# One core, cross-attention and an eight-expert layer: queries as split products behind the keys, counts amid the last logits, gathers by half rows, main rows first in the last piece

## The chip, the cores and the metric

One core of a Trainium2 chip. The metric is the device time of one execution in microseconds (us); the median over the runs counts. Three runs of the kernel before took 1266.21, 1267.04 and 1268.52 us.

## The reference, cut to what matters

512 tokens (8 batches of 64) of width 512 pass three residual steps, each on a layer-normed input:

```python
x = x + cross_attention(layernorm(x), ctx)   # 16 heads, 1601 keys per batch, masked softmax
x = x + (h @ W_q.T) @ h.T @ h                # h = layernorm(x), per batch, no softmax
logits = layernorm(x) @ gate_w + gate_b      # 8 experts, the 2 best per token, softmax of the two
x = x + sum_e cw[:, e] * (relu(xn @ w1[e] + b1[e]) @ w2[e] + b2[e])      # inner width 2048
```

## The kernel before, in words

The tokens are four tiles of 128 rows (`TT`); the width is four chunks of 128 (`C`). Products that need more than one reduced-precision pass are **split**: an operand is stored as a rounded part `_hi` (type fp32r, made by ACT) and the rest `_lo` (made by DVE or POOL), and TensorE (PE) sums hi·hi, lo·hi and hi·lo: three products for one. `plain` (line 859) uses fp32 operands instead, without parts.

The program is written engine by engine; the order on each queue is the order of the code, and engines meet at counting semaphores.

**The start.** SP loads the key weights and the first context chunk in two halves, then context chunk 1, the tokens (`xin`), the query weights (`qwraw`), context chunks 2 and 3 (each once a buffer of `raw` is free), value weights, the second half of the key weights, the mask, the tokens again into `xs`, and the value bias. The first keys of batch 0 are eight items (`key_item`, 12 products of 400 columns each; items 2k and 2k+1 read context chunk k, the first two items, L946, are written out by hand). ACT drains an item (`key_hi`, L604), DVE takes its low part (`key_lo`, L1336). DVE makes the low parts of chunks 0 and 1 (L1323, L1326), POOL of 2 and 3 (L530). Between them DVE normalises the tokens in place (`statistics`, `norm_weights`, L1296); PE turns them (16 transposes, L955), ACT copies them out as `xnT`; and behind items 4 and 5 PE computes the queries with `plain` (L859): 4 output blocks of 4 products, each of fp32 and 512 columns. Items 6 and 7 follow, and then the scores of batch 0 (L890) and the values (L852). POOL adds the value bias to `xs` (L538) behind chunk 3.

**The eight batches** (47 to 900 us) alternate scores, softmax, values, weighted sums and the next batch's keys.

**The middle** (900 to 960 us). The second residual step works on tiles 0 to 2 (`EARLY` = 3) ahead of tile 3. Its last part: DVE normalises tiles 0 to 2, copies the diagonal blocks of tile 3's scores (`blocks`, L1525), PE forms tile 3's values (`self_values`, L1034), DVE adds and normalises tile 3. For the gate PE turns the tiles, computes logits of tiles 0 to 2 and of tile 3 (`logits`), and counts with small bf16 products how many earlier tokens chose the same expert (`earlier_tokens`, L1082), from `chosen` (L1558), which gives each token a slot. DVE builds one-hot tiles `pick` (L1570), and PE gathers the rows of expert 0 (`gather`, L1096): per tile eight products of 176 columns into two banks, `yb[2]` for chunks 0, 1 and `yb[3]` (`pv`) for chunks 2, 3. ACT and DVE split the gathered rows into `xg` (`gathered`, L591 and L1586), and the first products of expert 0 (`hidden`, L1167 and L1169) begin.

**The experts.** Each has 176 slots, 128 "main" and 48 "tail" rows, and four pieces of 512 inner columns: `hidden` (32 products), then `second` (L1186 to L1190): for each of four chunks three products into `yb[0]` for the main rows and two into `yb[1]` for the tail, whose low parts share a tile. Experts 0 to 6 go out as rows and are fetched back by token (`add_rows`, L1612). The last one is scattered by products instead: `outputs` copies both banks (ACT `y_hi`, DVE `y_lo`), and `last_scatter` (L1150, L1154) multiplies them by the one-hot `put`, per token tile into its own bank (`last_banks`); DVE adds each to `xs` (L1629) and SP stores it.

```python
plain(yb[m_][:], lambda c: qwraw[:, c, m_ * P:(m_ + 1) * P],
      lambda c: xnT[:, c]).then_inc(t_full, 1)
```

## Time and profile before

| what | us |
|---|---|
| runs, median of three | 1267.04 |
| the profiled execution's own time | 1268.82 |
| its span, first to last instruction | 1267.0 |
| PE busy | 1235.8 |
| DVE busy | 841.1 |
| ACT busy | 671.5 |
| POOL busy | 159.6 |

The span is what the rows below are measured in; 1.82 us of the execution's own time lie around it. The mean granted clock is 0.991 of full speed. An "idle before" in brackets behind a row is the time for which that engine stood still before it, with what ended the wait; PE is TensorE's products and PEld its weight loads, which run beside them.

### The profile page before, as it was taken

The numbers are of one execution on the slowest core, as the hardware profiler recorded it, in microseconds if no ns is written. First come the engines' busy times: TensorE is split into PE (matmuls) and PEld (weight loads), VectorE is DVE, ScalarE is ACT, GpSimd is POOL, SyncE is SP. The second block draws the span as 40 slices with busy tenths as digits, with TensorE's granted clock in tenths as the row PEclk, the third lists the DMA queues.
The fourth block names the chain that finished last, engine by engine and source line by source line (L and its number), as shares of the span: only waits on it lengthen the run. The fifth ranks groups of instructions, "written<-read, shape, count | busy, mean of one in ns | idle before, by whom it ended". The sixth has DMA issues, their size and how long they took to land.

```text
span 1267.0 us, 22208 instructions
## 1 busy us (share of the span) xinstructions
PE 1235.8 (98%) x8493; PEld 1152.3 (91%) x8493; DVE 841.1 (66%) x2206; ACT 671.5 (53%) x1195; POOL 159.6 (13%) x86
## 2 busy tenths in 40 slices
PE   6999999999999999999999999999989999999997
PEld 5799999999999999999999999999778888988886
DVE  4565666565665656656566665776768788877877
ACT  5345534644554563554455355454543776767673
POOL 2203100400310130040013004000013000000012
PEclk9999999999999999999999999999988999999999
DMA  9001300220220031022003002200316777667663
GB/s 334 28 1 49 121 1 1 89 81 1 89 81 1 1 101 69 1 89 80 2 18 119 34 1 89 94 2 1 110 68 227 253 241 261 236 241 256 229 221 119
DMA packets 61570, 127.97 MB, mean 101 GB/s; under 512 B 3660, under 2 KB 21208, under 8 KB 61352
## 3 DMA queue, kind: packets, MB, share of 16 engines
q1 hardware_dynamic: 59304, 120.02, 27.5%
q0 software_dynamic: 2176, 6.72, 1.6%
q8 instruction: 61, 1.00, 0.3%
q14 instruction: 29, 0.24, 0.1%
HBM read 121.06 MB, written 14.32 MB: 107 GB/s over the span
## 4 chain that ended last, share of the span: by engine, by line
PE 92%; DVE 3%; ACT 2%; DMA 1%; issue 1%; POOL 0%; SPq 0%; POOLq 0%; DVEq 0%
PE ptp L852 24%; PE work L852 21%; PE work L1167 8%; PE pv L997 7%; PE ptp L981 7%; PE work L890 6%; PE work L1169 3%; PE ptp L1186 2%; PE ptp L1189 2%; PE ptp L1187 2%; PE ptp L1188 2%; PE ptp L1190 2%; DMA raw<-in_ctxT 1%; PE work L859 1%; DVE pt L1424 1%; PE ptp L859 1%
## 5 line engine op out<-in xcount | busy, mean ns | idle before, releaser
L852 PE MATMUL ptp<-vw_hi,cx_hi 128*128 128x256 f32 x832 | 241.8, 291 | 0.0
L852 PE MATMUL ptp<-vw_hi,cx_lo 128*128 128x256 f32 x832 | 235.4, 283 | 0.0
L852 PE MATMUL ptp<-vw_lo,cx_hi 128*128 128x256 f32 x832 | 235.4, 283 | 0.0
L530 POOL TENSOR_TENSOR cx_lo<-raw,cx_hi 128x1664 fp32r<-128x1664 f32 x30 | 113.7, 3790 | 667.3 <-ACT cx_hi L591 667.3
L852 PE MATMUL work<-cx_hi,kw_hi 128*128 128x400 f32 (+1 forms) x504 | 175.0, 347 | 1.8 <-POOL cx_lo L530 1.7
L852 PEld LDWEIGHTS ptp<-vw_hi,cx_hi 128*128 128x128 f32 x832 | 159.3, 192 | 17.0 <-issue 17.0
L852 PE MATMUL work<-cx_hi,kw_lo 128*128 128x400 f32 (+1 forms) x504 | 173.8, 345 | 0.0
L852 PE MATMUL work<-cx_lo,kw_hi 128*128 128x400 f32 (+1 forms) x504 | 173.4, 344 | 0.0
L1424 DVE TENSOR_TENSOR pt<-ptp,pt 128x512 fp32r<-128x512 f32 (+1 forms) x224 | 141.3, 650 | 34.3 <-ACT pt L591 30.8
L1336 DVE SCALAR_TENSOR_TENSOR kk_lo<-work,biasT,kk_hi 128x400 fp32r<-128x400 f32 (+1 forms) x128 | 79.0, 633 | 122.5 <-ACT kk_hi L604 122.0
L852 PEld LDWEIGHTS ptp<-vw_lo,cx_hi 128*128 128x128 f32 x832 | 159.3, 191 | 0.0
L852 PEld LDWEIGHTS ptp<-vw_hi,cx_lo 128*128 128x128 f32 x832 | 159.3, 191 | 0.0
L591 ACT ACTIVATE pt<-ptp 128x512 fp32r<-128x512 f32 (+1 forms) x224 | 125.1, 567 | 49.2 <-PE ptp L981 46.0
L1167 PE MATMUL work<-xg,w_hi 128*128 128x352 f32 x512 | 145.5, 359 | 4.1 <-issue 1.9
L997 PE MATMUL pv<-pt,vv 128*128 128x256 f32 x806 | 146.2, 303 | 3.1 <-DVE pt L1424 3.1
L604 ACT ACTIVATE kk_hi<-work,biasT 128x400 fp32r<-128x400 f32 (+1 forms) x128 | 74.5, 596 | 130.6 <-PE work L852 128.2
L665 ACT ACTIVATE pr<-pr,nmx 128x1602 f32<-128x1602 f32 x64 | 104.6, 1634 | 70.2 <-DVE nmx L1417 70.2
L1393 DVE TENSOR_TENSOR vv<-ptp,vv 128x256 fp32r<-128x256 f32 (+1 forms) x112 | 45.4, 405 | 141.4 <-ACT vv L591 141.0
L1409 DVE CUSTOM_DVE_ANT_0 pr<-work,negmask 128x400 f32<-128x400 f32 (+1 forms) x256 | 133.6, 569 | 0.5
L618 ACT ACTIVATE vv<-ptp 128x256 fp32r<-128x256 f32 (+1 forms) x112 | 40.7, 364 | 170.5 <-PE ptp L852 170.3
L1169 PE MATMUL work<-xg,w_lo 128*128 128x176 f32 x512 | 126.1, 246 | 0.0
L981 PE MATMUL ptp<-ident,pr 128*128 128x128 f32 x832 | 124.6, 272 | 0.5 <-issue 0.5
(274 smaller groups left out, 2374.6 us busy)
## 6 DMA issues: line engine op xcount, KB each, us to landing
w1raw<-in_w SPq DMA_DIRECT2D x32, 1024.0 KB, 5.1
w2raw<-in_w SPq DMA_DIRECT2D x32, 1024.0 KB, 6.9
raw<-in_ctxT SPq DMA_DIRECT2D x31, 832.0 KB, 6.5
pr<-in_mask SPq DMA_DIRECT2D x8, 800.5 KB, 4.6
xrow<-x_rows SPq DMA_DIRECT2D x7, 256.0 KB, 6.0
y_rows<-y_out_rows POOLq DMA_DIRECT2D x7, 256.0 KB, 2.4
xin<-in_x SPq DMA_DIRECT2D x1, 1024.0 KB, 9.8
qwraw<-in_qwT SPq DMA_DIRECT2D x1, 1024.0 KB, 11.9
```

What stands on the lines that cost most here:

```text
L530: pool.tensor_tensor(cx[1][:, :, sl], raw[:, k % 2], cx[0][:, :, sl].bitcast(F32), ALU.subtract).then_inc(c_lo, 1)
L591: act.activation(dst, src, ACT.Copy).then_inc(signal, 1)
L665: act.activation(row, row, ACT.Exp, bias=nmx[:, r:r + 1], accum_out=total).then_inc(exp_done, 1)
L852: last = pe.matmul(dst, lhs(i, c), rhs(j, c), start=(c == 0 and (i, j) == (0, 0)), stop=(c == n - 1 and (i, j) == (1, 0)))
L890: ins = pe.matmul(wide(work[bank_of(last, both[rt])], k), qbd[i][rows, cc, :], kk[j][rows, cc, keys(k)], start=(i, j) == (0, 0), stop=(i, ...
L981: ins = pe.transpose(ptp[j % PTD][:, (2 * n + rt) * P:(2 * n + rt + 1) * P], pr[:, (2 * g + rt) % 4, (first + n) * P:(first + n + 1) * P], ...
L997: ins = pe.matmul(sums[:, rt * 2 * P:(rt + 1) * 2 * P], vv[:, kt, g % 2, rt].rearrange("p a d -> p (a d)"), pt[:, j % PTD, n, rt].rearrang ...
L1167: pe.matmul(work[f][:, 0:2 * SLOTS], w1s[0][:, s, c, f * P:(f + 1) * P], xg[:, c].rearrange("p i n -> p (i n)"), start=c == 0, stop=False)
L1169: last = pe.matmul(work[f][:, 0:SLOTS], w1s[1][:, s, c, f * P:(f + 1) * P], xg[:, c, 0], start=False, stop=c == C - 1)
L1336: dve.scalar_tensor_tensor(out=kk[1][:, m, sl], in0=wide(work[bank], k), scalar=biasT[:, col:col + 1], in1=kk[0][:, m, sl].bitcast(F32), o ...
L1409: dve.tensor_tensor_reduce(pr[:, a % 4, sl], wide(bank, k), negmask[:, sl], SCALE, LOWEST, ALU.add, ALU.max, smx[:, a, k:k + 1]).then_inc( ...
L1424: dve.tensor_tensor(pt[:, j % PTD, 0:n, :, 1, :], ptp[j % PTD][:, 0:n * 2 * P].rearrange("p (n r d) -> p n r d", n=n, r=2), pt[:, j % PTD, ...
```

## The change

- **Start.** `x` is loaded once, into `xs`. The query weights are loaded behind context chunk 3. The key weights' second half waits until the first half's parts are made. The value bias is loaded when PE has turned the tokens, and POOL adds it in batch 4.
- The two first key items are interleaved by half of the rows and by pass.
- DVE makes the low parts of all four chunks of batch 0; within the normalisation, while the root is computed on ACT, it does the low parts of items 0 and 1 and of chunk 2 (`meanwhile`). ACT writes the normalised tokens into `hn` (scale and bias per row).
- Items 4 and 5 stand ahead of the transposes, items 6 and 7 behind them, and the queries last, as split products: `qw_hi`/`qw_lo` and `xnT` hi/lo, 48 products of 512 columns in place of 16 of fp32. `qw_lo` lies where `qwraw` lay.
- **Middle.** `blocks` for tile 3 stands ahead of the third tile's normalisation. Tile 3's logits are two pieces around the counts. `gather(0)`, then the second counts, `gather(1)`, then tiles 2 and 3 by half rows. `hidden` waits for each half of the gathered rows at the product that reads it. DVE makes the low part of the first `w2` piece ahead of the gathered rows.
- **End.** In the last expert's last piece the 12 main products stand ahead of the 8 tail products (`last_second`), ACT copies the main bank when those 12 are done, and `last_scatter` takes main rows of tiles 0 to 2 first, then the tail of tiles 0 and 1, then the rest.

The diff, cut to its core:

```diff
@@ sync
-            sp.dma_start(xin[:], x.rearrange("(t p) d -> p t d", p=P)).then_inc(ld_x, 16)
-            sp.dma_start(qwraw[:], qwT.rearrange("(c p) n -> p c n", p=P)).then_inc(ld_qw, 16)
+            sp.dma_start(xs[:], x.rearrange("(t p) d -> p t d", p=P)).then_inc(ld_x, 16)
             load_chunk(0, 2)
             load_chunk(0, 3)
+            sp.dma_start(qwraw[:], qwT.rearrange("(c p) n -> p c n", p=P)).then_inc(ld_qw, 16)
...
-            sp.dma_start(xs[:], x.rearrange("(t p) d -> p t d", p=P)).then_inc(ld2[0], 16)
+            sp.wait_ge(t_full, C + 1)
             sp.dma_start(vb, v_b.broadcast_to([P, D])).then_inc(ld2[0], 16)
@@ gpsimd
-            pool.wait_ge(c_lo, 2)
-            for k in range(2, NKC):
-                ctx_lo(0, k)
-            pool.wait_ge(ld2[0], 32)
-            for t in range(TT):
-                pool.tensor_tensor(xs[:, t], xs[:, t], vb, ALU.add).then_inc(vb_done, 1)
+            pool.wait_ge(c_lo, NKC)
             for b in range(1, B):
                 for k in range(NKC):
                     ctx_lo(b, k)
+                if b == B // 2:
...
+                        pool.tensor_tensor(xs[:, t], xs[:, t], vb, ALU.add).then_inc(vb_done, 1)
@@ scalar
+            ctx_hi(0, 2)
             root(1, range(TT))
-            ctx_hi(0, 2)
             first_keys(range(2, 4))
+            ctx_hi(0, 3)
+            act.wait_ge(ln_scale, 1)
+            for t in range(TT):
+                act.activation(hn[:, t], xs[:, t], ACT.Identity, bias=stat[:, 52 + t:53 + t],
+                               scale=stat[:, 32 + t:33 + t]).then_inc(ln1, 1)
+            first_keys(range(4, 6))
+            act.wait_ge(ld_qw, 16)
+            copy(qw_hi[:], qwraw[:], q_hi)
             for c in range(C):
                 act.wait_ge(t_full, c + 2)
-                copy(xnT[:, c], yb[c][:], t_out)
+                copy(xnT[0][:, c], yb[c][:], t_out)
+            first_keys(range(6, FIRST_K))
...
+                if isinstance(o, int) and o == 0:
+                    act.wait_ge(last_main, 1)
@@ tensor
+            for j in range(4, 6):
+                pe.wait_ge(w_free, j - 3)
+                key_item(0, 0, j, work[j % 4])
             pe.wait_ge(ln1, TT)
...
-            for m_ in range(C):
-                plain(yb[m_][:], lambda c: qwraw[:, c, m_ * P:(m_ + 1) * P],
-                      lambda c: xnT[:, c]).then_inc(t_full, 1)
             for j in range(6, FIRST_K):
                 pe.wait_ge(w_free, j - 3)
                 key_item(0, 0, j, work[j % 4])
+            Q_READY = {(0, 0): [(q_hi, 1), (t_out, C + 1)], (1, 0): [(q_lo, 1)], (0, 1): [(xt_lo, C)]}
...
+            for m_ in range(1, C):
+                products(yb[m_][:], lambda i, c: qw[i][:, c, m_ * P:(m_ + 1) * P],
+                         lambda i, c: xnT[i][:, c]).then_inc(t_full, 1)
...
+            last_logits(range(0, 2))
             pe.wait_ge(chosen_done, 1)
             earlier_tokens(range(EARLY), work[1])
+            last_logits(range(2, C)).then_inc(m_full, 1)
             gather(0)
-            gather(1)
             pe.wait_ge(chosen_done, 2)
             earlier_tokens(range(EARLY, TT), work[2])
-            gather(2)
-            gather(3)
+            gather(1)
+            for cs in (range(0, 2), range(2, C)):
+                gather(2, cs)
+                gather(3, cs)
...
+                for t in range(TT - 1):
+                    rows(t, 0)
                 pe.wait_ge(y_lo, ST)
+                rows(0, 1).then_inc(y_put, 1)
+                rows(1, 1).then_inc(y_put, 1)
+                rows(TT - 1, 0)
+                for t in range(2, TT):
+                    rows(t, 1).then_inc(y_put, 1)
...
+            def last_second():
+                s, n, p = (NP - 1) % 2, LASTE, NP - 1
...
+                    for lhs, w in ((slice(0, P), 0), (slice(0, P), 1), (LO_MAIN, 0)):
+                        last = pe.matmul(yb[0][:], hs[:, s, f, lhs], w2s[w][:, s, f], start=False,
+                                         stop=(f == FC - 1 and lhs == LO_MAIN))
+                last.then_inc(last_main, 1)
...
-                if p == 0:
-                    pe.wait_ge(xg_lo, 2 * (n + 1))
...
+                        if p == 0 and f == 0 and c % 2 == 0:
+                            pe.wait_ge(xg_lo, 2 * n + c // 2 + 1)
@@ vector
+            norm_weights(1, range(TT), (0, 1))
+            dve.scalar_tensor_tensor(out=stat[:, 52:52 + TT], in0=mv[:, :, 0], scalar=-1.0, in1=stat[:, 32:32 + TT],
+                                     op0=ALU.mult, op1=ALU.mult).then_inc(ln_scale, 1)
...
-            layer_norm(xs, hn, ln2, 4, range(EARLY))
+            norm_weights(4, range(EARLY))
+            for t in range(EARLY - 1):
+                normed(xs, hn, ln2, t)
             blocks(EARLY, yb[1])
+            normed(xs, hn, ln2, EARLY - 1)
...
+            w2_part(0, 0)
             gathered(0)
```

Three places in the order of the instructions. First DVE from the tokens' statistics on to the first low parts of keys, ahead of the queries; `kk_lo` is an item's low part, `cx_lo` a chunk's. Before:

```order
L1326 TENSOR_TENSOR cx_lo<-raw,cx_hi 128x4x416 [waits context_hi]
L1274 BN_STATS stat<-xin 128x6 [waits x_loaded]
L1284 TENSOR_SCALAR stat<-stat 128x4 [waits vector_step]
L1286 RECIPROCAL stat<-stat 128x4 [waits root_ready]
L1296 TENSOR_SCALAR xin<-xin,stat 128x512 [waits vector_step]
L1336 SCALAR_TENSOR_TENSOR kk_lo<-work,biasT,kk_hi 128x400 [waits keys_values_hi] x6
```

and with the change:

```order
L1344 TENSOR_SCALAR stat<-stat 128x4 [waits vector_step]
L1379 SCALAR_TENSOR_TENSOR kk_lo<-work,biasT,kk_hi 128x400 [waits keys_values_hi] x2
L1400 TENSOR_TENSOR cx_lo<-raw,cx_hi 128x4x416 [waits context_hi]
L1350 RECIPROCAL stat<-stat 128x4 [waits root_ready]
L1411 SCALAR_TENSOR_TENSOR stat<-stat 128x4 [waits vector_step]
L1379 SCALAR_TENSOR_TENSOR kk_lo<-work,biasT,kk_hi 128x400 [waits keys_values_hi] x2
L1400 TENSOR_TENSOR cx_lo<-raw,cx_hi 128x4x416 [waits context_hi]
L1379 SCALAR_TENSOR_TENSOR kk_lo<-work,biasT,kk_hi 128x400 [waits keys_values_hi] x2
L1556 TENSOR_TENSOR qw_lo<-qwraw,qw_hi 128x2048 [waits q_weight_hi]
```

Chunk 2's low part has come from POOL's queue to DVE's, ahead of the reciprocal, and the four normalising passes over the tokens have left DVE.

Second PE from the transposes of tile 3 to the first gather (`work3<-ident,hn` turns tile 3, `ptp1<-gw,hT` are its logits). Before:

```order
L904 MATMUL work3<-ident,hn 128x128 x4
L859 MATMUL ptp1<-gw,hT 128x8 x4
L1082 MATMUL work1<-chosen,before 128x8
L1082 MATMUL work1<-chosen,ones16 128x8
L1082 MATMUL work1<-chosen,before 128x8
L1082 MATMUL work1<-chosen,ones16 128x8 x2
L1082 MATMUL work1<-chosen,before 128x8
L1096 MATMUL ptp2<-pick,xn_hi 128x176
```

and with the change:

```order
L922 MATMUL work3<-ident,hn 128x128 x4
L1129 MATMUL ptp1<-gw,hT 128x8 x2
L1108 MATMUL work1<-chosen,before 128x8
L1108 MATMUL work1<-chosen,ones16 128x8
L1108 MATMUL work1<-chosen,before 128x8
L1108 MATMUL work1<-chosen,ones16 128x8 x2
L1108 MATMUL work1<-chosen,before 128x8
L1129 MATMUL ptp1<-gw,hT 128x8 x2
L1122 MATMUL ptp2<-pick,xn_hi 128x176
```

The counts of tiles 0 to 2 have moved ahead of two of the four logit products of tile 3.

Third PE at the very end, the last scatter (`ptp2`, `pv`, `work0`, `work1` are the banks of token tiles 0 to 3). Before:

```order
L1150 MATMUL ptp2<-y_hi,put 128x512
L1150 MATMUL pv<-y_hi,put 128x512
L1150 MATMUL work0<-y_hi,put 128x512
L1150 MATMUL work1<-y_hi,put 128x512
L1150 MATMUL ptp2<-y_lo,put 128x512
L1150 MATMUL pv<-y_lo,put 128x512
L1150 MATMUL work0<-y_lo,put 128x512
L1150 MATMUL work1<-y_lo,put 128x512
L1154 MATMUL ptp2<-y_hi,put 128x512
```

and with the change:

```order
L1184 MATMUL ptp2<-y_hi,put 128x512
L1184 MATMUL ptp2<-y_lo,put 128x512
L1184 MATMUL pv<-y_hi,put 128x512
L1184 MATMUL pv<-y_lo,put 128x512
L1184 MATMUL work0<-y_hi,put 128x512
L1184 MATMUL work0<-y_lo,put 128x512
L1184 MATMUL ptp2<-y_hi,put 128x512
```

The last row of each is the first product of the tail rows: the main rows of the fourth tile (`work1`) have moved behind the tail rows of tiles 0 and 1, so six products, not eight, stand ahead of it.

## Rows read from the trace of the kernel before

**Rows 1.** Parts 1 and 4 of the page: busy time; the chain.

```profile
PE 1235.8 (98%) x8493; PEld 1152.3 (91%) x8493; DVE 841.1 (66%) x2206; ACT 671.5 (53%) x1195; POOL 159.6 (13%) x86
...
PE 92%; DVE 3%; ACT 2%; DMA 1%; issue 1%; POOL 0%; SPq 0%; POOLq 0%; DVEq 0%
```

**Rows 2.** Windows: stretch, length, busy and count by engine, granted clock, DMA share, GB/s.

```profile
19.60:24.40 4.80, 2.05 (x17) 1.76 (x17) 3.24 (x7) 3.66 (x7) 3.85 (x1) 1.00 1.07 407
...
47.10:850.00 802.90, 799.65 (x5938) 769.29 (x5938) 495.79 (x1432) 398.71 (x729) 106.12 (x28) 1.00 0.14 48
...
941.20:958.20 17.00, 14.51 (x75) 14.32 (x75) 11.67 (x55) 6.15 (x9) 6.66 (x5) 0.50 0.14 54
```

**Rows 3.** Timeline of the start: start, duration, engine, line, operation, count, idle before.

```profile
12.57 1.89 DVE L1326 TENSOR_TENSOR cx_lo<-raw,cx_hi 128x1664 fp32r<-128x1664 f32 x1 [1.91 <-ACT cx_hi L591]
...
17.30 0.17 DVE L1284 TENSOR_SCALAR stat<-stat 128x4 f32<-128x4 f32 x1
...
18.63 1.60 ACT L591 ACTIVATE cx_hi<-raw 128x1664 fp32r<-128x1664 f32 x1 [0.92 <-DMA raw<-in_ctxT]
...
20.73 1.53 PE L955 MATMUL ptp<-ident,xin 128*128 128x128 f32 x12 [1.05 <-DVE xin L1296]
...
24.40 0.42 PE L852 MATMUL work<-cx_hi,kw_hi 128*128 128x400 f32 x1 [1.71 <-POOL cx_lo L530]
...
28.88 10.46 PE L859 MATMUL ptp<-xnT,qwraw 128*128 128x512 f32 x24
...
32.70 7.01 POOL L538 TENSOR_TENSOR xs<-xs,hn 128x512 f32<-128x512 f32 x4
...
47.09 0.45 PE L890 MATMUL work<-kk_hi,qbd_hi 64*128 64x400 f32 x2
...
48.52 0.45 PE L890 MATMUL work<-kk_hi,qbd_hi 64*128 64x400 f32 x2 [0.62 <-DVE kk_lo L1336]
```

**Rows 4.** Groups by form, DVE and ACT, 0 to 48 us: count, busy us, mean ns, idle.

```profile
L1336 DVE SCALAR_TENSOR_TENSOR kk_lo<-work,biasT,kk_hi 128x400 fp32r<-128x400 f32 x6 | 3.5, 628 | 6.2 <-ACT kk_hi L604 6.2
...
L655 ACT ACTIVATE qT<-ptp,biasT 128x512 f32<-128x512 f32 x3 | 2.1, 687 | 5.6 <-PE ptp L859 5.6
...
L591 ACT ACTIVATE kw_hi<-kwraw 128x512 fp32r<-128x512 f32 x2 | 1.3, 629 | 2.2 <-DMA kwraw<-in_kwT 2.2
```

**Rows 5.** Timeline of the middle, 933 to 972 us.

```profile
933.51 0.47 DVE L1525 COPY pre<-ptp 64x64 f32<-64x64 f32 x2
...
934.03 1.77 PE L1034 MATMUL ptp<-hn,pre 128*128 128x512 f32 x2 [0.94 <-DVE pre L1525]
...
942.46 0.18 DVE L1558 TENSOR_TENSOR chosen<-best 128x24 bf16<-128x24 f32 x1
...
944.64 0.49 PE L1096 MATMUL ptp<-pick,xn_hi 128*128 128x176 f32 x1 [0.71 <-DVE pick L1570]
...
951.80 0.31 PE L1111 MATMUL ptp<-chosen,ones 128*128 128x8 bf16 x4
...
953.20 0.63 PE L1167 MATMUL work<-xg,w_hi 128*128 128x352 f32 x1 [1.09 <-DVE xg L1586]
...
971.72 0.40 PE L1167 MATMUL work<-xg,w_hi 128*128 128x352 f32 x1 [0.90 <-DVE hf L1666]
```

**Rows 6.** Timeline of the end, from 1247 us.

```profile
1247.04 0.43 PE L1186 MATMUL ptp<-w_hi,h 128*128 128x512 f32 x1
...
1249.63 5.51 DVE L1612 SCALAR_TENSOR_TENSOR xs<-got_rows,wk,xs 128x512 f32<-128x512 f32 x8
...
1255.94 0.39 PE L1190 MATMUL ptp<-w_lo,h 128*128 128x512 f32 x1
...
1256.36 1.09 ACT L591 ACTIVATE y_hi<-ptp 128x512 fp32r<-128x512 f32 x2 [7.10 <-PE ptp L1190]
...
1257.11 0.48 PE L1150 MATMUL ptp<-y_hi,put 128*128 128x512 f32 x1 [0.78 <-ACT y_hi L591]
...
1259.79 0.75 DVE L1629 SCALAR_TENSOR_TENSOR xs<-ptp,cw,xs 128x512 f32<-128x512 f32 x1 [1.43 <-PE ptp L1154]
```

More of the change, by code:

```diff
@@ L631, in _ @@
             act.wait_ge(ld_kw0, 16)
-            copy(kw[0][:, FIRST_C, first], kwraw[:, FIRST_C, first], kw0_hi)
+            copy(kw[0][:, FIRST_C, first], kwraw[:, FIRST_C], kw0_hi)
             act.wait_ge(ld_c0, 16)
@@ L635, in _ @@
             act.wait_ge(ld_kw[0], 16)
-            copy(kw[0][:, REST_C, first], kwraw[:, REST_C, first], w_hi)
+            copy(kw[0][:, REST_C, first], kwraw[:, REST_C], w_hi)
             act.wait_ge(ld_raw[0], 16)
@@ L777, in outputs @@
                 for i in range(ST):
+                    if i and isinstance(o, int) and o == 0:
+                        act.wait_ge(p2_used, NP * (e + 1))
                     copy(ys[0][:, i], yb[i][:], y_hi)
@@ L967, in _ @@
                 key_item(0, 0, j, work[j % 4])
+            Q_READY = {(0, 0): [(q_hi, 1), (t_out, C + 1)], (1, 0): [(q_lo, 1)], (0, 1): [(xt_lo, C)]}
+            pe.wait_ge(xt_lo, 1)
+            for i, j in Q_READY:
+                for ready, n in Q_READY[i, j]:
+                    pe.wait_ge(ready, n)
+                for c in range(C):
+                    last = pe.matmul(yb[0][:], qw[i][:, c, 0:P], xnT[j][:, c], start=(c == 0 and (i, j) == (0, 0)),
+                                     stop=(c == C - 1 and (i, j) == (0, 1)))
+            last.then_inc(t_full, 1)
+            for m_ in range(1, C):
+                products(yb[m_][:], lambda i, c: qw[i][:, c, m_ * P:(m_ + 1) * P],
+                         lambda i, c: xnT[i][:, c]).then_inc(t_full, 1)
             pe.wait_ge(w_lo, 3)
@@ L1084, in earlier_tokens, with gather @@
                 last.then_inc(m_full, 1)
-            def gather(t):
+            def gather(t, cs=range(C)):
                 if t < EARLY:
@@ L1092, in gather @@
                 pe.wait_ge(pick_done, t + 1)
-                for c in range(C):
+                for c in cs:
                     dst = yb[2 + c // 2][:, (c % 2) * SLOTS:(c % 2 + 1) * SLOTS]
@@ L1099, in gather, with last_logits @@
                         last.then_inc(xg_full, 1)
+            def last_logits(cs):
+                for c in cs:
+                    last = pe.matmul(yb[1][:, EARLY * E:TT * E], hT[:, c, EARLY * P:T], gw[:, c],
+                                     start=(c == 0), stop=(c == C - 1))
+                return last
+            pe.wait_ge(m_out, copied(f"turn1_{EARLY}"))
+            last_logits(range(0, 2))
             pe.wait_ge(zeroed, 7)
@@ L1229, in expert @@
                         biases(range(0, 2))
-                    second(ph, e, p)
+                    if last and not ph and p == NP - 1:
+                        last_second()
+                    else:
+                        second(ph, e, p)
                     if p == 0 and isinstance(n, int) and n == 0:
@@ L1284, in norm_weights @@
                 dve.tensor_scalar(v, mv[:, ts[0]:ts[-1] + 1, 1], EPS, None, ALU.add).then_inc(var_done, 1)
+                for j in meanwhile:
+                    first_key(j)
+                if meanwhile:
+                    first_ctx_lo(2)
                 dve.wait_ge(root_done, o)
@@ L1309, in convert_mask, with key_lo @@
                                   ALU.is_gt, ALU.mult).then_inc(mask_done, 1)
+            def key_lo(h, j, bank):
+                k, m = j // 2, j % 2
+                sl = keys(k)
+                col = C + 2 * h + m
+                dve.scalar_tensor_tensor(out=kk[1][:, m, sl], in0=wide(work[bank], k),
+                                         scalar=biasT[:, col:col + 1], in1=kk[0][:, m, sl].bitcast(F32),
+                                         op0=ALU.add, op1=ALU.subtract).then_inc(w_free, 1)
             def weight_lo(i, w, whole):
```

141 lines of the change are left out of this document (78 added, 63 removed).

## The prediction

> **What bounds the kernel now.** I read the page first: TensorE (PE) is busy for 1235.8 of 1267.0 us and 92% of the chain that ended last is its work [rows 1]. A change pays only where PE stands still, where its work shrinks, or at the ends. The list of PE's idle stretches then shows where it stands: at the start, in the middle before the first expert, at the end. In the batches there is next to nothing: 3.25 us in 803 [rows 2]. The change touches those three places, so I read the timeline of each [rows 3, 5, 6]; the reader should look at the bracket behind a row, which names the wait that ended last.
>
> **The start.** Before, PE waits 1.05 us for the normalised tokens and 1.71 us for chunk 2's low part, made on POOL [rows 3]; the 16 fp32 query products begin at 28.88, two key items follow, and the scores begin at 47.09. The second score pair waits another 0.62 us for the last key's low part.
>
> With the change, step by step, on DVE. The statistics end where they do now, at 17.30 + 0.17 = 17.47. Then two low parts of keys at 0.63 [rows 4] and chunk 2's low part at 1.89 (the price of chunk 1's [rows 3]), with gaps: 20.7. That needs ACT's rounded part of chunk 2, for which ACT waited on the load until 18.63 [rows 3]. The 1 MB of query weights now stand behind it; at some 400 GB/s [rows 2] that is 2.6 us, so chunk 2 lands near 16 and is rounded (1.60) by 17.6. PE, done with items 2 and 3 at 19.7 (20.73 − 1.05), restarts at 20.8 instead of 24.40.
>
> From there PE has no gap by this count. Items 4 and 5 cost 28.88 − 24.40 = 4.48, to 25.3. The transposes cost 2.0 (20.73 to 22.70), to 27.3. Items 6 and 7 cost again 4.45, to 31.7. The queries: 48 split products of 512 columns. Split products of that width start (1255.94 − 1247.04)/39 = 0.228 us apart [rows 6], so 48 are 10.9, to 42.6, and the scores begin near 42.85, **4.25 earlier**. Their second pair no longer waits (the keys' low parts are done by 34): 0.62 more. **Start: −4.9 us.**
>
> What must hide beside PE: the normalisation on ACT, four passes at 0.63 (a copy of that size) to 0.69 (with a bias, from PSUM) [rows 4], begins when DVE's scale is ready, at 21.9 (20.7 and seven small steps of 0.17 [rows 3]), and ends at 24.4 to 24.7, before PE wants it at 25.3; without that cover each late microsecond is one of PE's. Behind items 4 and 5 ACT copies the query weights (1.60·2048/1664 = 2.0, to 27.9) and the turned tokens (four of 0.6, to 30.3); DVE takes the weights' low part (1.89·2048/1664 = 2.3, to 30.2) and the tokens' (four of 0.7 to 0.8, scaled from 0.63 for 400 columns, to 33.0 to 33.4). The third query pass reads the last of these and starts at 31.7 + 8·0.228 = 33.5. The margin is 0.1 to 0.5. Behind PE's queries DVE still does the value weights' and the key weights' low parts and the query blocks; behind the second query block's copy (31.7 + 24·0.228 + 0.69 = 37.9) they need some 3 to 4 us and end near 41.5, 1 before PE asks.
>
> The query products also shrink. 16 fp32 products took 47.09 − 28.88 − 4.48 = 13.7 us, 0.86 each or 3.8 of the split ones. The Trainium skill ("FP8 and Floating Point Precision", section TensorE Precision Notes) states four passes for full FP32; by that, three passes would cost 13.7·3/4 = 10.3 instead of my 10.9 and the prediction would be 0.6 us lower. I keep the row for products of the same type.
>
> Moved to batch 4: POOL's four additions, 7.01 us [rows 3]. There 28 POOL subtractions (106 us) run beside batches in which PE loses 3.25 in all [rows 2]; in proportion 7 us cost 0.2. I take 0; the upper bound, if DVE stood still for all of it and nothing covered that, is 7.0. SP now waits for the transposes (27.3) before the value bias, and batch 1's chunks stand behind that wait; before, chunk (1, 0) waited for chunk 2's low part to 24.3, and nobody reads it for half a batch. Nothing.
>
> **The middle.** Three terms. (1) The blocks of tile 3 are copied one normalising pass earlier, some 0.4; PE waited 0.94 for them [rows 5]. Bounds 0 and 0.5. (2) `chosen` is ready at 942.64, but the counts stand behind all of tile 3's logits, and the first gather waits 0.71 for the one-hot tile [rows 5]. Counting between the logits brings the one-hot tile 0.75 earlier, and the second half of the logits fills the wait; the gather starts 0.6 earlier beyond term 1, at 943.65 instead of 944.64. (3) Gathering the halves apart lets ACT and DVE split the first half while PE gathers the second. Then the first expert's products no longer wait 1.09 [rows 5] but some 0.15, for the second half. The gathers take 951.80 − 944.64 = 7.16 as now, to 950.8, the totals 0.3 more; the first half is complete a quarter of that earlier, at 949.0, and ACT's copy is done by 949.8. DVE must do the moved `w2` low part (2.3) before its own; its small steps end near 948, so that is 950.3, and PE wants the result at 951.1. Sum 0.4 + 0.6 + 0.9: products at 951.3 instead of 953.20. **Middle: −1.9.** In every later expert PE issues one more wait per piece 0; bounds 0 to 0.05 us for each of 7, taken as 0, since its queue then holds products.
>
> **The end.** The last `second` piece begins at 1255.94 − 19·0.228 = 1251.6; its 12 main products end near 1254.5, where ACT copies the bank (half of 1.09 [rows 6]). DVE is in the added rows until 1249.63 + 5.51 = 1255.14 and makes the main low part by 1255.8. So six scatter products follow the last tail product at once, at 1256.17, instead of 1257.11. ACT's copy of the tail is now its first behind the products, 1256.36 to 1256.9; DVE follows to 1257.7, PE at 1257.9 with two products, and the first addition starts at 1258.65 instead of 1259.79 [rows 6]. The four additions stay one behind another, as do the stores. **End: −1.15** (bounds 0.6 and 1.3: the tail chain ACT, DVE, PE alone, or a shorter handover).
>
> **Sum.** 4.9 + 1.9 + 1.15 = 7.95. The span of 1267.0 becomes 1259.05, and the profiled execution's 1268.82 becomes 1260.9. That execution lies 1.78 above the median of the runs, 1267.04; from the median I predict **1259.1 us**.
>
> **The rivals.**
> - *The start is starved* (0.15). ACT and DVE hand over some dozen times between 15 and 34 us, with margins of 0.1 to 0.9. If chunk 2 lands no earlier than before, its low part ends at 22.3 and 1.55 of the gain goes: 1260.6. For: DMA is saturated there (1.07) [rows 2]. Against: less stands ahead of it.
> - *The middle's gain is taken back* (0.10). At 971.72 PE waits 0.90 for DVE's hidden sum [rows 5]; if DVE gets there no earlier, all 1.9 go: 1261.0. Against: DVE's work ahead of that wait moves with PE, and loses 2.3 us by the moved `w2` part.
> - *The end does not move* (0.06). If the copies and additions alone set it: 1260.2.
> - *Slower, by the clock* (0.03). PE's granted clock was at half (1.2 GHz) from 941.2 to 958.2, with PE busy 14.51 of 17.00, behind waits of under a microsecond; yet at full from 19.6 to 24.4 with PE busy only 2.05 of 4.80 [rows 2]. If it fell in the new wait from 19.7 to 20.8 and stayed at half through keys and queries, their 21.8 us would double: 1259.1 + 21.8 = 1280.9. It decides against the change beyond 16 us at half clock. The Trainium skill ("TensorE: Matmul & The Clock Gate", section HAM oscillation) says that a PE that waits between bursts falls to half clock; the 4.80 us above do not show it.
> - The low stretch in the middle can also begin or end elsewhere; a shift of 3 us at half clock is 1.5 us of time, either way.
>
> **How the numbers follow.** Forecast 0.66, rivals 0.15, 0.10, 0.06 and 0.03. Low end: start 5.5, middle 2.2, end 1.3 and 1.5 of clock make 10.5, so 1256.5; high end: starved start and middle without its third term, 1261.5, and 1 us of clock or POOL. Range **1256.5 to 1262.5**. A measurement tells 0.2%, 2.5 us, from no change. Every case but the clock, and two or three together with a bad clock, lies beyond that: faster 0.92, same 0.05, slower 0.03.
>
> **What would show it.** Right: the scores begin near 42.9 with no PE wait above 0.3 between 21 and 42; the query products 0.23 apart; the first gather about 1.0 and the first expert product 1.9 earlier against the tokens' last residual; six scatter products directly behind the tail. Wrong: a PE wait in front of the transposes or the third query pass (ACT or DVE late), a wait on DVE for the gathered rows, or a batch 4 longer than its neighbours.

## The result, and the profile after

The changed kernel took 1256.8 us, the median of four runs (1255.62 to 1258.19); the kernel before took 1266.62 beside it. The ratio is 0.9917, with a 95% interval of 0.990 to 0.9935. From the 1267.04 of the prediction that is 10.5 less (8.2 to 12.7); forecast were 7.95 less, 1259.1. Measured again (e9) it took 1256.88, ratio 0.9926 (0.9914 to 0.9939), 9.4 less. So the direction was right, and the gain was 1.5 to 2.5 larger than the sum, though the interval of the second measurement (7.7 to 10.9 less) still holds the forecast's 7.95. Both times lie at the low edge of the stated range, 1256.5.

The profiled executions lie further apart than the medians: spans of 1253.9 and 1267.0, 13.1. The one of before lies 1.78 above its median, that of the changed kernel is the fastest of its four. Hence the tables below compare stretches, and several profiles where there are some.

The page of the changed kernel, its parts 1 and 4 (against [rows 1]):

```profile
PE 1229.8 (98%) x8509; PEld 1154.5 (92%) x8509; DVE 845.3 (67%) x2210; ACT 676.1 (54%) x1200; POOL 149.1 (12%) x84
...
PE 89%; DVE 5%; ACT 2%; DMA 2%; POOL 1%; issue 1%; SPq 0%; ACTq 0%; DVEq 0%
```

PE's work shrank by 6.0 us and its idle time by 7.1 (31.2 to 24.1). Busy time by stretch:

```profile
19.00:19.74 0.74, 0.03 (x2) 0.03 (x1) 0.71 (x3) 0.68 (x2) 0.00 (x0) 1.00 0.95 321
19.74:42.00 22.26, 22.26 (x118) 20.06 (x120) 17.09 (x28) 15.47 (x20) 0.00 (x0) 1.00 0.63 212
42.00:850.00 808.00, 805.02 (x5979) 774.66 (x5978) 500.63 (x1447) 403.16 (x738) 111.16 (x32) 1.00 0.14 48
934.80:948.10 13.30, 12.58 (x61) 12.31 (x62) 10.26 (x37) 3.87 (x7) 6.89 (x4) 0.50 0.11 41
```

(The columns are those of [rows 2].) From 19.74 to 42 PE is busy without a break. POOL's 111.16 now include the four additions; PE still loses only 2.98 us in 808. The granted clock is at half in one stretch of at least 13.3 us, where before it was in one of 17.00 [rows 2] and a short one ahead of it.

**The start**, timeline (against [rows 3]):

```profile
16.02 1.60 ACT L599 ACTIVATE cx_hi<-raw 128x1664 fp32r<-128x1664 f32 x1 [0.49 <-DMA raw<-in_ctxT]
16.63 1.17 DVE L1379 SCALAR_TENSOR_TENSOR kk_lo<-work,biasT,kk_hi 128x400 fp32r<-128x400 f32 x2
17.71 1.88 DVE L1400 TENSOR_TENSOR cx_lo<-raw,cx_hi 128x1664 fp32r<-128x1664 f32 x1
19.74 0.42 PE L870 MATMUL work<-cx_hi,kw_hi 128*128 128x400 f32 x1 [0.71 <-DVE cx_lo L1400]
21.04 2.92 ACT L656 ACTIVATE hn<-xs,stat 128x512 f32<-128x512 f32 x4
...
26.85 2.29 DVE L1556 TENSOR_TENSOR qw_lo<-qwraw,qw_hi 128x2048 fp32r<-128x2048 f32 x1 [1.17 <-ACT qw_hi L599]
...
32.20 0.62 PE L989 MATMUL ptp<-xnT_lo,qw_hi 128*128 128x512 f32 x2
...
41.36 0.45 PE L908 MATMUL work<-kk_hi,qbd_hi 64*128 64x400 f32 x2
```

The steps come in the order and with the durations of the prediction; chunk 2 is rounded at 16.02 instead of 18.63, PE restarts at 19.74, the third query pass (32.20) has no wait, and the scores begin at 41.36, not 47.09. The second score pair no longer waits.

**The middle**: DVE's one-hot tile and PE's gather.

```profile
934.62 1.00 PE L1129 MATMUL ptp<-gw,hT 128*128 128x8 f32 x4
935.66 0.18 DVE L1650 SCALAR_TENSOR_TENSOR place<-work,chosen 128x24 f32<-128x24 f32 x1 [0.74 <-PE ptp L1129]
...
936.34 0.48 PE L1122 MATMUL ptp<-pick,xn_hi 128*128 128x176 f32 x1 [0.72 <-DVE pick L1655]
...
943.66 0.64 PE L1224 MATMUL work<-xg,w_hi 128*128 128x352 f32 x1
```

The gather waits 0.72, as it did before (0.71 [rows 5]): DVE's `place` stood still until PE had done the last logits, though the counts stand ahead of those logits on PE. The first expert's products, which waited 1.09 [rows 5], start at once.

**A later expert**, where nothing was forecast. The kernel before, first products of the third expert (timeline):

```profile
1028.71 0.53 DVE L1586 TENSOR_TENSOR xg<-ptp,xg 128x352 fp32r<-128x352 f32 x1
1029.16 0.52 DVE L1586 TENSOR_TENSOR xg<-pv,xg 128x352 fp32r<-128x352 f32 x1
...
1029.39 0.39 PE L1190 MATMUL ptp<-w_lo,h 128*128 128x512 f32 x1
1029.80 0.42 PE L1167 MATMUL work<-xg,w_hi 128*128 128x352 f32 x1
```

and the changed kernel:

```profile
1018.19 0.52 DVE L1671 TENSOR_TENSOR xg<-ptp,xg 128x352 fp32r<-128x352 f32 x1
1018.63 0.51 DVE L1671 TENSOR_TENSOR xg<-pv,xg 128x352 fp32r<-128x352 f32 x1
1018.72 0.40 PE L1247 MATMUL ptp<-w_lo,h 128*128 128x512 f32 x1
1018.95 0.33 PE L1224 MATMUL work<-xg,w_hi 128*128 128x352 f32 x1
```

DVE splits the gathered rows in two halves, 0.45 apart. Before, PE's next start stood 0.41 behind the last `second` product (the others stand 0.23 apart), 0.12 behind the end of the second half. With the change it stands 0.23 behind: only the first half had to be there. The step from 0.41 to 0.23 is too short for a bracket, so no list of waits shows it; the period of an expert does, six times 37.06 to 37.08 before, and 36.86, 36.80 and four times 36.79 after. From the second expert's first product to the eighth's that is 222.4 before and 220.8 after.

**The end** (against [rows 6]):

```profile
1242.20 0.60 ACT L599 ACTIVATE y_hi<-ptp 128x512 fp32r<-128x512 f32 x1 [5.28 <-PE ptp L1206]
...
1242.90 0.69 DVE L1705 TENSOR_TENSOR y_lo<-ptp,y_hi 128x512 fp32r<-128x512 f32 x1
...
1243.59 0.39 PE L1211 MATMUL ptp<-w_lo,h 128*128 128x512 f32 x1
1243.82 0.40 PE L1184 MATMUL ptp<-y_hi,put 128*128 128x512 f32 x1
1244.02 0.60 ACT L599 ACTIVATE y_hi<-ptp 128x512 fp32r<-128x512 f32 x1 [1.22 <-PE ptp L1211]
...
1246.23 0.75 DVE L1714 SCALAR_TENSOR_TENSOR xs<-ptp,cw,xs 128x512 f32<-128x512 f32 x1 [0.89 <-PE ptp L1184]
```

The scatter follows the last tail product directly (1243.59, 1243.82), and the first output addition starts 2.64 behind that product, where it was 3.85 (1259.79 − 1255.94 [rows 6]): 1.21 earlier.

The two profiled executions, stretch by stretch:

| stretch, up to | forecast | profiled pair |
|---|---|---|
| second pair of scores, batch 0, to the first values | −4.9 | −6.6 |
| first products of expert 0 | −1.9 | −2.9 |
| last piece of expert 7 | 0 | −2.8 |
| first output addition | −1.15 | −1.2 |

They add up to 13.5; the stores behind the additions took 0.4 longer. Two of these steps hold more than the change. Up to the first products of expert 0 the clock was at 0.50 for 15.4 us before (934.4 to 937.8, 941.2 to 953.2) and for 9.0 after (934.65 to 943.66); half of the difference, 3.2, is an upper estimate of what that gave to the −2.9. And of the −2.8, the six periods give 1.6, the one from the first expert to the second 1.1; that one lies anywhere from 37.3 to 39.8 in the profiles below.

### The profile page after: what moved, and what is told of

Same layout as the page of the kernel before. It is cut to its first block, busy times and chain, and to the rows that moved or that the text cites. A ratio compares the mean times of both kernels' runs of the same rounds, so it can differ in the third digit from the quotient of the medians.

```text
span 1253.9 us, 22256 instructions
## 1 busy us (share of the span) xinstructions
PE 1229.8 (98%) x8509; PEld 1154.5 (92%) x8509; DVE 845.3 (67%) x2210; ACT 676.1 (54%) x1200; POOL 149.1 (12%) x84
## 4 chain that ended last, share of the span: by engine, by line
PE 89%; DVE 5%; ACT 2%; DMA 2%; POOL 1%; issue 1%; SPq 0%; ACTq 0%; DVEq 0%
PE ptp L870 25%; PE work L870 21%; PE pv L1024 7%; PE work L1224 7%; PE ptp L1008 7%; PE work L908 6%; PE work L1226 3%; PE ptp L1243 2%; PE ptp L1246 2%; PE ptp L1244 2%; PE ptp L1245 2%; PE ptp L1247 2%; PE work L877 1%; DVE pt L1498 1%; POOL x_rows L580 1%; ACT pt L599 1%
## 5 line engine op out<-in xcount | busy, mean ns | idle before, releaser
L538 POOL TENSOR_TENSOR cx_lo<-raw,cx_hi 128x1664 fp32r<-128x1664 f32 x28 | 106.2, 3791 | 670.1 <-ACT cx_hi L599 670.1
```

The source lines that it names most:

```text
L538: pool.tensor_tensor(cx[1][:, :, sl], raw[:, k % 2], cx[0][:, :, sl].bitcast(F32), ALU.subtract).then_inc(c_lo, 1)
```

## The experiments

The times of before beside the runs were 1265.87 (e1 to e4), 1266.97 (e5 to e8) and 1265.69 (e9 to e12).

**e1: the start alone**, on the kernel before.

```diff
-            sp.dma_start(xin[:], x.rearrange("(t p) d -> p t d", p=P)).then_inc(ld_x, 16)
-            sp.dma_start(qwraw[:], qwT.rearrange("(c p) n -> p c n", p=P)).then_inc(ld_qw, 16)
+            sp.dma_start(xs[:], x.rearrange("(t p) d -> p t d", p=P)).then_inc(ld_x, 16)
...
-                plain(yb[m_][:], lambda c: qwraw[:, c, m_ * P:(m_ + 1) * P],
-                      lambda c: xnT[:, c]).then_inc(t_full, 1)
+                products(yb[m_][:], lambda i, c: qw[i][:, c, m_ * P:(m_ + 1) * P],
+                         lambda i, c: xnT[i][:, c]).then_inc(t_full, 1)
```

> The kernel before with the start of the change alone (split queries behind the keys, chunks 2 and 3 rounded earlier, POOL's additions in batch 4). The prediction's step: the scores begin 4.25 earlier and their second pair saves another 0.62, 4.9 in all, so the time is 1262.1. Theory: the 6.6 that the changed kernel's trace shows at the scores is 5.6 to 6 of the change and up to 1 of loads that happened to land earlier in that execution; so 1261.0 to 1262.1 by the median. Rival: all 6.6 belong to the change, because less stands ahead of chunks 1 and 2 in the queue: 1260.4 and chunk 1 rounded on ACT near 10.2 rather than 10.95. Batch 4 with POOL's four additions takes as long as its neighbours within 0.1 by theory; a standing DVE would add up to 7.

1261.52, ratio 0.9965 (0.9951 to 0.9978): 4.4 less (2.8 to 6.2). PE restarts at 20.61, the scores at 42.44, chunk 1 is rounded at 11.07:

```profile
20.61 0.42 PE L865 MATMUL work<-cx_hi,kw_hi 128*128 128x400 f32 x1 [0.36 <-DVE cx_lo L1362]
...
42.44 0.45 PE L903 MATMUL work<-kk_hi,qbd_hi 64*128 64x400 f32 x2
```

Both are within 0.5 of the forecast's 20.8 and 42.85, and chunk 1 comes no earlier than in the kernel before (10.95). So the start's 6.6 in the profiled pair holds about a microsecond of luck with the loads. Over all profiles: with the old start (before, e2, e3, e4) the scores begin at 46.19 to 47.09, mean 46.76; with the new one (nine profiles, without e8) at 40.83 to 43.47, mean 41.96. That is 4.8 against the forecast's 4.25. From there to the first values it is 2.18 or 2.19 with the old start and 1.29 or 1.30 with the new one, so the second pair gives 0.9 more, not the 0.62 of its bracket: 5.7 in all. Batch 4 takes 109.20 in the changed kernel (423.51 to 532.71), like its neighbours; POOL's additions take 5.04 there, not 7.01, and cost nothing that can be seen:

```profile
456.05 5.04 POOL L549 TENSOR_TENSOR xs<-xs,hn 128x512 f32<-128x512 f32 x4
```

**e2: the waits by halves alone**, on the kernel before.

```diff
-                if p == 0:
-                    pe.wait_ge(xg_lo, 2 * (n + 1))
...
+                        if p == 0 and f == 0 and c % 2 == 0:
+                            pe.wait_ge(xg_lo, 2 * n + c // 2 + 1)
```

> The kernel before with one edit: a piece 0 of an expert waits for each half of its gathered rows where it first reads it, not for both ahead of its first product. The prediction priced this in the later experts at nothing (a wait more to issue, 0 to 0.05 each). Theory: in the kernel before, the first products of each later expert wait for DVE's second low part, and with the edit for the first only; that is 0.45 to 1.0 for the second expert and 0.29 for each of the six behind it, and 0.4 to 0.6 for the first expert: 2.6 to 3.3 in all, so 1263.7 to 1264.4. Rival 1: the 0.29 come from the rest of the change (layout of the loop's code, DVE and ACT in another phase), and this edit gives 0.4 to 0.6 for the first expert alone: 1266.5. Rival 2: the wait moves to the second half, 0 in all: 1267.

1263.31, ratio 0.9984 (0.9975 to 0.9993): 2.0 less (0.9 to 3.2), by the medians 2.6. Two lines, which were costed at nothing for seven experts, give about half of what the start gives. A later expert takes 36.79 to 36.84. And the first expert:

```profile
948.12 0.53 DVE L1586 TENSOR_TENSOR xg<-ptp,xg 128x352 fp32r<-128x352 f32 x1 [1.40 <-ACT xg L591]
948.79 0.63 PE L1167 MATMUL work<-xg,w_hi 128*128 128x352 f32 x1 [0.24 <-DVE xg L1586]
948.98 0.53 DVE L1586 TENSOR_TENSOR xg<-pv,xg 128x352 fp32r<-128x352 f32 x1 [0.33 <-ACT xg L591]
```

PE starts before DVE has begun the second half, and waits 0.24 instead of 1.09, although the rows are gathered whole here.

**e3: the middle without the waits by halves**, on the kernel before.

```diff
+            last_logits(range(2, C)).then_inc(m_full, 1)
...
+            for cs in (range(0, 2), range(2, C)):
+                gather(2, cs)
+                gather(3, cs)
...
+            w2_part(0, 0)
             gathered(0)
```

> The kernel before with the middle's moves (blocks a pass earlier, counts amid tile 3's logits, the gather of tiles 2 and 3 by halves, the w2 low part ahead), but with one wait for both halves of the gathered rows. The prediction's terms without the third are 0.4 + 0.6 = 1.0, so 1266.0. Theory: the blocks' term holds (0.4 to 0.6), the counts' term does not, since the one-hot tile waits for all of tile 3's logits by the order in which the counter is raised (0.1 to 0.4), and the gathered rows come 0.2 to 0.4 earlier; 0.7 to 1.4 in all, 1265.6 to 1266.3. What TensorE's clock does in the stretch from 930 to 960 can shift this by 1.5 to 3 either way. Rival: the moved w2 part makes DVE late for the gathered rows: a wait above 1.09 ahead of the first expert's products, 0 to +1, 1267 to 1268.

1265.36, ratio 0.9994 (0.9985 to 1.0003): 0.8 less, not told from nothing. Term (1) shows in part. e2, with the old order, and this run, both with the clock at 1.00 there:

```profile
930.72 1.16 PE L859 MATMUL ptp<-gT,hT 128*128 128x128 f32 x8 [0.69 <-ACT gT L591]
...
937.84 0.64 PE L904 MATMUL work<-ident,hn 128*128 128x128 f32 x4
```

```profile
931.49 1.16 PE L859 MATMUL ptp<-gT,hT 128*128 128x128 f32 x8 [0.69 <-ACT gT L591]
...
933.20 1.35 DVE L1305 TENSOR_SCALAR hn<-xs,stat 128x512 f32<-128x512 f32 x1
...
938.51 0.64 PE L904 MATMUL work<-ident,hn 128*128 128x128 f32 x4
```

Behind the products of `gT` (tile 3's scores) its values start after 1.73, in e2 after 2.11: 0.38 earlier. But the third normalising pass, now behind the blocks and beside POOL's subtraction for `xn_lo`, takes 1.35 instead of 0.54, and PE turns tile 3 after 7.02 instead of 7.12: 0.10 is left of the term. (That POOL causes the longer pass was not tested by itself.) The gather still waits 0.71, and the first expert's products wait as long as before:

```profile
951.15 0.63 PE L1176 MATMUL work<-xg,w_hi 128*128 128x352 f32 x1 [1.09 <-DVE xg L1598]
```

**e4: the end alone**, on the kernel before.

```diff
+                    if last and not ph and p == NP - 1:
+                        last_second()
+                    else:
+                        second(ph, e, p)
```

> The kernel before with the end of the change alone (main rows of the last piece summed ahead of the tail rows, and scattered while the tail is copied). Prediction and theory agree: the first output addition starts 1.15 to 1.3 earlier behind the last product, 1265.8. Rival: the additions are bound by DVE's added rows and the stores, so the end does not move: 1267.0. Which: six scatter products directly behind the last tail product, or a wait of 0.78 there as before.

1265.40, ratio 0.9994 (0.9985 to 1.0003). The time alone does not tell 1.15 from nothing; the trace does, against the 3.85 of the kernel before: no wait behind the last tail product, and the first addition at 1258.97, 2.64 behind that product, as in the changed kernel.

```profile
1256.33 0.39 PE L1180 MATMUL ptp<-w_lo,h 128*128 128x512 f32 x1
1256.56 0.40 PE L1153 MATMUL ptp<-y_hi,put 128*128 128x512 f32 x1
```

**e5: the changed kernel without the waits by halves** (the diff of e2 backwards).

> The changed kernel with one wait for both halves of the gathered rows ahead of an expert's first product again. Theory: the changed kernel's gain beyond the prediction lies in these waits, so this kernel is 2 to 3 slower than the changed one, near 1259 to 1260 by the median, and its later experts again take 37.07 each instead of 36.79; the wait ahead of the first expert's products is back (0.8 to 1.1), although the gather still goes by halves. Rival: the excess comes from elsewhere; then 1257 to 1257.5, and 36.79 for an expert.

1259.89, ratio 0.9942 (0.9929 to 0.9956), against 0.9917 and 0.9926 of the change: 2.0 to 3.2 slower. That is the forecast's 1259.1, near enough. The first expert waits its 1.09 again, behind a gather by halves; a later one has its wait back and takes 37.13 to 37.20:

```profile
946.61 0.63 PE L1224 MATMUL work<-xg,w_hi 128*128 128x352 f32 x1 [1.09 <-DVE xg L1671]
...
1020.91 0.39 PE L1247 MATMUL ptp<-w_lo,h 128*128 128x512 f32 x1
1021.49 0.42 PE L1224 MATMUL work<-xg,w_hi 128*128 128x352 f32 x1 [0.20 <-DVE xg L1671]
```

**e6: the counts first.** In the list by which the middle's counter is read, two names change places; the counter itself was already raised by the counts first.

```diff
-           "own3", "turn1_0", "turn1_1", "turn1_2", "logits0", "turn1_3", "logits1", "earlier0", "earlier1", "total", "places", "weights",
+           "own3", "turn1_0", "turn1_1", "turn1_2", "logits0", "turn1_3", "earlier0", "logits1", "earlier1", "total", "places", "weights",
```

> The changed kernel with two names exchanged in the list by which the middle's PSUM counter is read, so that the one-hot tile of the first three tiles waits for the counts alone and not for the rest of tile 3's logits too. Theory: the gather's wait of 0.72 falls to 0 to 0.15 and the time by 0.5 to 0.7, which the medians can hardly tell (1256.1). Rival: the one-hot tile is late for another reason (DVE's residual of tile 3, 0.68, stands ahead of it), and the wait stays above 0.4.

1255.49 (1255.04 to 1255.74), ratio 0.9910 (0.9895 to 0.9925). It was run twice more (e10, e11): 1255.25 and, one run, 1254.83.

**e9: the changed kernel once more**, unedited.

> The changed kernel once more, unedited, for a second profile and on the same chip as the two that follow. Theory: the time is 1256.5 to 1257.5 again; the scores begin within 1 of 41.36, since only the loads' landing differs; the later experts take 36.79 each again; the stretch at 0.50 of TensorE's clock may begin and end elsewhere. Rival: the 36.79 or the start's 6.6 were that execution's luck, and 37.07 or a start of 4.3 to 4.9 shows here.

1256.88. Here the scores begin at 43.47, 2.1 later than in the first profile (the second half of context chunk 0 is rounded at 9.38 instead of 7.95, chunk 1 at 11.60 instead of 10.20, chunk 2 at 17.63 instead of 16.02), and the later experts take 36.79 to 36.85 each again. The spread of the start belongs to the loads; the expert's period hardly spreads.

**e10: the counts first, beside e9 on one chip.**

> The kernel with the counts first once more, against the changed kernel on the same chip. Theory: 0.5 to 1.3 faster than the changed kernel (its gather's wait of 0.72 is gone). Rival: the difference of the medians seen before was the spread of the runs: 0 to 0.3.

1255.25 against 1256.88, ratios 0.9916 (0.9903 to 0.9929) and 0.9926. The timeline:

```profile
935.31 1.00 PE L1129 MATMUL ptp<-gw,hT 128*128 128x8 f32 x4
935.52 0.17 DVE L1650 SCALAR_TENSOR_TENSOR place<-work,chosen 128x24 f32<-128x24 f32 x1
...
936.19 0.48 PE L1122 MATMUL ptp<-pick,xn_hi 128*128 128x176 f32 x1
```

`place` starts while PE is in the second half of the logits, and the gather has no bracket: the 0.72 are gone. From the first of tile 3's logits to the gather it is 1.92 here, 1.89 in e6, e11 and e12, and 2.75 to 2.77 in the changed kernel, e3, e5, e8 and e9: 0.85 earlier. In three comparisons (one with the single run of e11) this version is 1.3 to 2 below the changed kernel; the intervals of the ratios overlap, so what goes beyond 0.85 may be spread. It is the fastest version that was run.

**e11: the same kernel, one execution** (its label speaks of another edit; the kernel is that of e6).

> The kernel with the counts first, for a third profile of it: where the stretch at 0.50 of TensorE's clock begins and ends, and whether PE still goes from the counts to the gather without a wait. Theory: no wait above 0.15 there. Rival: a wait of 0.3 or more.

No wait ahead of the gather. The clock's stretch at 0.50 runs from about 932.4 to 945.9.

**e12: the counts first, tiles 2 and 3 gathered by whole rows.**

```diff
-            for cs in (range(0, 2), range(2, C)):
-                gather(2, cs)
-                gather(3, cs)
+            gather(2)
+            gather(3)
```

> The kernel with the counts first, but tiles 2 and 3 gathered by whole rows as before, so that of the middle's third term only the waits by halves are left. The prediction gave the gather by halves 0.9 together with the wait that it lets PE skip. Theory: the waits by halves do nearly all of it; PE waits 0 to 0.3 ahead of the first expert's products, and the time is 0 to 0.4 above the kernel with the counts first. Rival: the copies of the first half need the gather by halves, and PE waits 0.5 to 0.9 there.

1255.61 against e10's 1255.25, not told apart. The first expert waits 0.24 instead of nothing, and its first product starts 7.71 behind the gather's first, as in e2; with both edits it is 7.32, with neither, or with the gather by halves alone (e3, e5), 8.56. So the waits by halves are worth 0.85, and the gather by halves 0.39 more once they are there.

```profile
943.78 0.63 PE L1223 MATMUL work<-xg,w_hi 128*128 128x352 f32 x1 [0.24 <-DVE xg L1670]
```

**e8: the query load ahead of chunk 2 again**, on the changed kernel.

```diff
+            sp.dma_start(qwraw[:], qwT.rearrange("(c p) n -> p c n", p=P)).then_inc(ld_qw, 16)
             load_chunk(0, 2)
             load_chunk(0, 3)
-            sp.dma_start(qwraw[:], qwT.rearrange("(c p) n -> p c n", p=P)).then_inc(ld_qw, 16)
```

> The changed kernel with the query weights' load (1 MB) ahead of chunk 2 again, as in the kernel before. Theory: chunk 2 lands 2 to 2.7 later, its low part ends near 22, and PE's wait there grows from 0.71 to 2.5 to 3.3, so the time grows by 1.8 to 2.6: 1258.6 to 1259.4. Rival: DVE's key lows set the end of that wait, or the load is spread over the queue so that chunk 2 loses little: 1256.8 to 1257.5.

1258.06, ratio 0.9935 (0.9921 to 0.9948); 1.2 above the change by the medians. Chunk 2 is rounded at 18.14 and PE waits 2.22:

```profile
18.14 1.60 ACT L599 ACTIVATE cx_hi<-raw 128x1664 fp32r<-128x1664 f32 x1 [2.05 <-DMA raw<-in_ctxT]
...
21.81 0.42 PE L870 MATMUL work<-cx_hi,kw_hi 128*128 128x400 f32 x1 [2.22 <-DVE cx_lo L1400]
```

The wait alone proves little: the scores begin at 43.41 here, but at 43.47 in e9, which has the change's order. The distance from chunk 1's rounding to chunk 2's is steadier: 7.68 here, 7.66 to 7.68 in the four profiles with the old start, 4.91 to 6.37 (mean 5.7) in the nine with the new one. So the order of the loads brings chunk 2 about 1.9 earlier. Against the mean of those nine (41.96) the scores are 1.5 late, close to the 1.55 of the rival "the start is starved"; the time, 1.2 by the medians, lies below the 1.8 to 2.6 expected, and the intervals of the ratios overlap.

**e7: filled waits.** The kernel of e6, with products of the identity with itself in front of four waits.

```diff
+            fill(yb[1], 5)
             pe.wait_ge(m_out, copied("q1"))
             self_scores(EARLY, yb[1])
+            fill(work[3], 4)
...
+            fill(work[2], 5)
             pe.wait_ge(m_out, copied(f"turn1_{EARLY}"))
             last_logits(range(0, 2))
+            fill(work[2], 2)
```

> The kernel with the counts first, and 16 products of the identity with itself (fp32, 128 columns, into banks that nobody reads then) in front of four waits of the middle, which they fill (0.69, 0.57, 0.69 and 0.28 in the changed kernel). The stretch at 0.50 of TensorE's clock cost some 6.7 in the changed kernel (13.3 at half) and up to 10 in the kernel before. Theory: the clock falls because PE waited and worked little from 924 to 936; with the waits filled it falls later or not at all: 0 to 6 faster than the kernel without the fill. Rival: the eight-column products of the logits (24 in 2.8) are what counts, or the phase alone; then the clock falls as before and the fill costs 0 to 0.4.

1256.61, ratio 0.9927 (0.9913 to 0.9940): no gain over e6. The trace shows a gain made and lost. Busy time by stretch, and PE's next wait:

```profile
937.90:944.60 6.70, 6.58 (x33) 6.49 (x33) 6.19 (x12) 1.33 (x3) 5.57 (x2) 0.50 0.12 43
948.00:961.90 13.90, 11.59 (x68) 10.31 (x67) 11.13 (x28) 4.54 (x10) 4.07 (x4) 0.99 0.61 209
961.90:965.30 3.40, 3.40 (x16) 3.40 (x16) 2.21 (x8) 2.26 (x2) 0.00 (x0) 0.53 1.04 393
```

```profile
954.38 0.69 DVE L1729 TENSOR_TENSOR xs<-xs,ptp 128x512 f32<-128x512 f32 x1 [2.34 <-PE pv L1265]
...
960.47 0.40 PE L1232 MATMUL work<-xg,w_hi 128*128 128x352 f32 x1 [2.31 <-DVE hf L1759]
```

The clock fell at 937.9 and rose at 944.6, 6.7 us at half instead of 13.5 to 17 in e6, e10, e11 and e12, and PE stood 3.0 ahead of the changed kernel at 948 (0.5 of it from the start). Then it waited 2.31 for DVE's hidden sums, where the changed kernel waits 0.88; the clock fell again, and 0.9 was left at 981. DVE was late because it had itself stood 2.34, until 954.38, for the bias products of PE, and then made two low parts of 2.29 ahead of those sums. Why the bias products reached it so late is open: PE starts them at 952.50, 1.88 ahead of DVE's addition, in the changed kernel 0.46 ahead (955.50 and 955.96). So here an earlier PE did not shorten the stretch; that DVE alone sets its end is not shown. Over e7's five executions the mean granted clock was 0.993 to 0.997, in e6 0.993 or 0.994, and they were no faster.

## Why the prediction was right, and where it was not

**The start** was right in its mechanism and nearly in its size: 4.4 by e1's time, 5.7 by the mean of the profiles, against 4.9. PE restarts at 19.2 to 21.3 in the nine profiles of the same start (mean 20.0), against the 20.8 of the working. One sign of a wrong step did show: in e5, e6, e9 and e12 PE waits 0.23 to 0.30 for ACT's normalised tokens in front of the transposes, so the cover that the prediction gave them is just short in some executions. The queries came as forecast: the 48 products take 11.0 (30.38 to 41.36), as worked out from the row of split products, and not the 10.3 of three quarters of 13.7: the fp32 product costs 3.8 of a split one here. The Trainium skill ("FP8 and Floating Point Precision", section TensorE Precision Notes) speaks of four passes; the rows give 3.8, and the row was the better guide by 0.6.

**The end** was right: 1.21 against 1.15, in the changed kernel and in e4.

**The middle**, 1.9 forecast. Term (1), the blocks (0.4), brought tile 3's values 0.37 earlier, and 0.10 of it was left at tile 3's transposes, since the third normalising pass took 1.35 instead of 0.54 (e3 and the changed kernel). Term (2), the counts amid the logits (0.6), did not show: the one-hot tile waits for a place in a list, and in that list the last logits stand ahead of the counts. The step read the order of PE's products and not the number that DVE waits for; from the first of tile 3's logits to the gather it is 2.75 to 2.77 with the change and 2.74 before, at half clock. With the list changed it is 1.89 to 1.92 (e6, e10). The old order takes 1.92 too where the clock is at 1.00 up to the counts (e1, e2), so the term is shown for half clock alone. Term (3), the first expert's wait of 1.09 (0.9), gave 1.24 (8.56 to 7.32 behind the gather), but mainly by the other edit: 0.85 by the waits, 0.39 by the halves of the gather. The three make 1.3, not 1.9; the rest of the profiled pair's 2.9 is, by the estimate above, luck with the clock.

**The step that failed** is the sentence behind it: "in every later expert PE issues one more wait per piece 0; bounds 0 to 0.05 us for each of 7, taken as 0, since its queue then holds products". It priced the wait that was added and not the one that was split. In every later expert the same first products had been waiting for DVE's second half. From the second expert's first product to the eighth's it is 222.3 to 222.9 in before, e1, e3 and e5, and 220.8 in every run with the split waits: 1.5 to 2.1 for six experts, 0.24 to 0.36 each. (e4 is left out, since a second stretch at 0.50 falls into one of its periods.) What the split gives to the second expert is not isolated by any run; the distance of DVE's two halves, 0.45, is an estimate of its bound. e2 and e5 measure 2.0 to 3.2 for the edit with the first expert's 0.85 in it. With 1.5 to 2.1 in place of the 0, the middle at 1.3, the end at 1.2 and the start at 4.4 to 5.7, the sum is 8.4 to 10.3; measured are 9.4 and 10.5. The range's low end had been made up of a larger start, middle and end and 1.5 of clock; that the time fell near it owes nothing to those. The period of an expert was there to be read in the trace of before: 0.41 between two starts where all others stand 0.23 apart.

The rival "the middle's gain is taken back" did not come about for the change (PE waits 0.88 there, as before), but in e7 1.4 of PE's 3.0 us are taken back there (2.31 against 0.88). The clock's stretch at half lay elsewhere in every profile and was no part of the change.

What stays open: the four parts, each alone, sum to 8.0 by their ratios, the whole to 9.4 and 10.5. The intervals (over 1 us each) allow that; whether the parts help each other was not settled. The wait of the second expert's first products differs from 0.1 to 1.95 between profiles; why was not tested.

## What to carry to other kernels

When an edit splits a wait, price it at every place that runs the same code, loops above all: a tenth of a microsecond that no bracket shows counts as often as the loop runs, and the period of an iteration shows it with little spread (36.77 to 36.86 here, where the start spreads by 2.6). Where a counter is read by position, the order in which the reader counts is part of the schedule: a step moved ahead on the writer's queue brings nothing until the reader's number moves too.
